# A two-layer graph kernel in fp32r: two node tiles alternate within 256 adjacency columns, and the weights are read with a step of two

### Which function is being tuned?

```python
def reference(x, adj, w):            # x 8192x256, adj 8192x8192, w 256x256, all float32
    h = relu(layernorm(x))
    xw = maximum(sign(h), 0) @ sign(w).T
    x = x + relu(adj @ xw)                                   # first layer
    h = relu(layernorm(x))
    mask = (adj > 0).astype(float32)
    mask = mask / maximum(sqrt(sum(mask * mask, axis=-1, keepdims=True)), 1e-12)
    inc = adj + mask
    return x + (inc @ h) / sum(inc, axis=-1, keepdims=True)  # second layer
```

### What does the change do?

The host packs the 512 columns of a batch's block in another order: within each 256 columns, the nodes of two tiles alternate (tile 0, tile 1, tile 0, ...). The new function `nodes(t)` names the columns of tile t: it starts at `t // 2 * 256 + t % 2` and takes 128 elements with a step of two. Three uses of it in the first layer and its counts, and two in the turning back, replace contiguous slices. In the second layer the adjacency parts stream in the new order, and the copy of the norms into PSUM reads the row of norms in two interleaved runs, so that it stands in the same order as the columns. The elementwise work on the adjacency batches keeps its shapes. The diff also drops empty lines at the top of the file.

```diff
+        def nodes(t, at=0):
+            return bass.DynSlice(at + t // 2 * 2 * P + t % 2, P, step=2)
+
...
-                nc.scalar.activation(norm_ps(q), nrow[:], ACT.Copy).then_inc(nrow_ready, 1)
+                nc.scalar.activation(norm_ps(q).rearrange("p (h e s) -> p h e s", e=P, s=2),
+                                     nrow[:].rearrange("p (h s e) -> p h e s", e=P, s=2),
+                                     ACT.Copy).then_inc(nrow_ready, 1)
...
                 for j in range(JB):
                     for t in range(TILES):
-                        at = j * GW + t * P
-                        mm(acc1(q, t, 0, D + 2), hi[:, b % PARTS, at:at + P], xw[:, JB * b + j, :],
+                        mm(acc1(q, t, 0, D + 2), hi[:, b % PARTS, nodes(t, j * GW)], xw[:, JB * b + j, :],
                            start=b == 0 and j == 0, stop=False, skip_group_check=True)
                 pe.wait_ge(lo_ready, k + 1)
                 for j in range(JB):
                     for t in range(TILES):
-                        at = j * GW + t * P
-                        ins = mm(acc1(q, t, 0, D + 2), lo[:, b % PARTS, at:at + P], xw[:, JB * b + j, :],
+                        ins = mm(acc1(q, t, 0, D + 2), lo[:, b % PARTS, nodes(t, j * GW)], xw[:, JB * b + j, :],
                                  start=False, stop=False, skip_group_check=True)
...
-                    ins = mm(acc1(q, t, D + 2, D + 4), folded[:, t * P:(t + 1) * P], ones[:],
+                    ins = mm(acc1(q, t, D + 2, D + 4), folded[:, nodes(t)], ones[:],
                              start=False, stop=False, skip_group_check=True)
...
# turn_last
                         ins = nc.tensor.transpose(final(t)[:, f * P:(f + 1) * P],
-                                                  turned[:, f, t * P:(t + 1) * P], eye[:])
+                                                  turned[:, f, nodes(t)], eye[:])
...
# turn_back
                         ins = nc.tensor.transpose(acc2(q, t)[:, f * P:(f + 1) * P],
-                                                  turned[:, f, t * P:(t + 1) * P], eye[:])
+                                                  turned[:, f, nodes(t)], eye[:])
...
     packed = np.ascontiguousarray(
-        adj.reshape(N // GW, GW, N // (JB * P), JB, P).transpose(0, 2, 4, 3, 1)).reshape(-1, BATCH)
+        adj.reshape(N // GW, TILES // 2, 2, P, N // (JB * P), JB, P).transpose(0, 4, 6, 5, 1, 3, 2)).reshape(-1, BATCH)
```

### What did one profiled run look like?

One profiled execution on the slowest core, in us unless ns is written; L12 is line 12 of the kernel. 1 busy time (PEld: TensorE's weight loads), 2 busy tenths in 40 slices (PEclk: granted clock), 3 DMA queues, 4 the chain that ended last, 5 costly groups with the idle time before them and its releaser, 6 DMA issues.

```text
span 2451.7 us, 40040 instructions
## 1 busy us (share of the span) xinstructions
PE 2428.0 (99%) x14704; PEld 2169.1 (88%) x14704; DVE 2248.9 (92%) x3648; ACT 1501.8 (61%) x1572; POOL 1255.6 (51%) x540
## 2 busy tenths in 40 slices
PE   7999999999999999999999999999999999999999
PEld 4999999999999999978888888888888888888887
DVE  5999999999999999999999999999999999999996
ACT  5899999999999999844334344334433434433443
POOL 3000000000000000089888898888888888888887
PEclk9999999999999999999999999999999999999999
DMA  7889888888988888987666666666666666656662
GB/s 265 297 294 301 300 300 300 298 300 298 300 299 300 297 299 298 328 295 231 203 202 212 196 214 208 197 218 204 210 206 202 212 196 210 211 197 218 199 206 94
DMA packets 204245, 601.66 MB, mean 245 GB/s; under 512 B 18384, under 2 KB 66832, under 8 KB 204048
## 3 DMA queue, kind: packets, MB, share of 16 engines
q1 hardware_dynamic: 152080, 545.59, 67.1%
q10 hardware_dynamic: 51968, 53.52, 6.7%
HBM read 574.36 MB, written 24.67 MB: 244 GB/s over the span
## 4 chain that ended last, share of the span: by engine, by line
PE 96%; ACT 1%; DVE 1%; DMA 1%; issue 1%; POOL 0%; ACTq 0%; DVEq 0%; SPq 0%; POOLq 0%
PE ps L832 38%; PE ps L778 19%; PE ps L784 19%; PE ps L838 19%; ACT hi_ring L300 1%; PE ps L873 1%; DMA x_group<-x_t 0%; PE ps L738 0%; ACT inc_ring L305 0%; DMA inc_ring<-x_t 0%; PE ps L746 0%; DVE h_group L493 0%; POOL h_lo L283 0%; DVE ps L660 0%; DVE inc_ring L666 0%
## 5 line engine op out<-in xcount | busy, mean ns | idle before, releaser
L289 POOL TENSOR_TENSOR lo_ring<-inc_ring,hi_ring 128x1024 fp32r<-128x1024 f32 x512 | 1233.6, 2411 | 1162.5 <-ACT hi_ring L421 1156.6
L421 ACT ACTIVATE hi_ring<-inc_ring 128x1024 fp32r<-128x1024 f32 x512 | 543.6, 1062 | 838.3 <-PE ps L838 640.3
L832 PE MATMUL ps<-hi_ring,h_high 128*128 128x512 f32 x2044 | 796.8, 390 | 2.1 <-ACT hi_ring L421 2.1
L832 PE MATMUL ps<-hi_ring,xw_and_ones 128*128 128x512 f32 x2044 | 795.4, 389 | 0.0
L666 DVE TENSOR_TENSOR inc_ring<-adj_ring,ps 128x512 f32<-128x512 f32 x1024 | 658.2, 685 | 83.0 <-POOL lo_ring L289 81.2
L501 DVE TENSOR_TENSOR lo_ring<-adj_ring,hi_ring 128x1024 fp32r<-128x1024 f32 x512 | 626.2, 1226 | 55.4 <-ACT hi_ring L300 53.8
L660 DVE SCALAR_TENSOR_TENSOR ps<-adj_ring,ps 128x512 f32<-128x512 f32 x1024 | 659.5, 690 | 0.4 <-DVE ps L559 0.2
L300 ACT ACTIVATE hi_ring<-adj_ring 128x1024 fp32r<-128x1024 f32 x512 | 537.4, 1053 | 69.0 <-PE ps L784 60.9
L778 PE MATMUL ps<-xw_and_ones,hi_ring 128*128 128x258 f32 x4096 | 577.3, 283 | 0.0
L784 PE MATMUL ps<-xw_and_ones,lo_ring 128*128 128x258 f32 x4096 | 573.0, 282 | 0.0
L838 PE MATMUL ps<-lo_ring,h_high 128*128 128x512 f32 x2044 | 547.0, 389 | 0.7 <-POOL lo_ring L289 0.6
(11 more groups left out here) (81 smaller groups left out, 329.2 us busy)
## 6 DMA issues: line engine op xcount, KB each, us to landing
adj_ring<-adj_packed SPq DMA_DIRECT2D x1024, 512.0 KB, 4.4
x_group<-x ACTq DMA_DIRECT2D x16, 512.0 KB, 8.7
x_scratch<-x_group ACTq DMA_DIRECT2D x16, 512.0 KB, 6.6
x_group<-x_scratch ACTq DMA_DIRECT2D x16, 512.0 KB, 5.1
hlo_scratch<-h_lo ACTq DMA_DIRECT2D x15, 512.0 KB, 4.8
out<-x_group ACTq DMA_DIRECT2D x15, 512.0 KB, 5.4
xw_and_ones<-hlo_scratch ACTq DMA_DIRECT2D x7, 1024.0 KB, 10.0
inc_ring<-x_t SPq DMA_DIRECT2D x8, 512.0 KB, 5.2
```

The costliest lines, as they stand in the source:

```text
L289: nc.gpsimd.tensor_tensor(lo[:, s, :], inc[:, s % INCS, :], hi[:, s, :].bitcast(F32), ALU.subtract).then_inc(lo_ready, 1)
L421: nc.scalar.activation(hi[:, b % PARTS, :], inc[:, b % INCS, :], ACT.Copy).then_inc(hi_ready, 1)
L832: mm(acc2_t(q, f), part[:, JB * b + j, at:at + P], hi[:, b % PARTS, j * GW:(j + 1) * GW], start=b == 0 and j == 0 and part is hhi, stop=Fa ...
```

### What were the times without the change?

| | before |
|---|---|
| median of three runs | 2453.26 us (2452.43 to 2453.34) |
| the profiled execution | 2453.39 us, span 2451.7 us |
| granted TensorE clock | 1.00 |
| TensorE matmuls busy | 2428.0 us (99%), 14,704 instructions |
| TensorE weight loads busy | 2169.1 us (88%) |
| VectorE busy | 2248.9 us (92%) |
| ScalarE busy | 1501.8 us (61%) |
| GpSimd busy | 1255.6 us (51%) |
| chain of waits: TensorE's share | 96%, of it the first layer's two matmul lines (778 and 784) 19% each |

### What was expected?

The prediction took TensorE to bound the first layer, so the sum was 8,192 times any move of the 120 ns matmul interval, copies and turning back being negligible. With no move likeliest, it forecast 2,452 us, range 2,412 to 2,462 us.

### Faster or slower?

Run time went up by 0.62%.

| | before | after |
|---|---|---|
| median | 2452.91 us (2452.43 to 2453.34, 4 runs) | 2467.98 us (2467.45 to 2468.69, 4 runs) |
| ratio, 95% interval | | 1.0062 [1.0044, 1.0079] |
| span of the profiled execution | 2451.7 us | 2466.0 us |

The change made the kernel slower, by 15.1 us in the medians and 14.3 us in the spans. TensorE's granted clock is 1.00 from 60 to 2420 us in both traces.

The account below looks back on a forecast made before the run.

Parts of the forecast that it names:

- TensorE sets the pace in the first layer, at 120 ns a matmul: First layer: TensorE never idles ahead of its 8,192 matmuls, which make 983 of the 2,451.7 us.
- nothing moves while the load stays under the interval: First layer's weight loads: overlapped by neighbours, a step of two costs nothing, 2,453 us; likeliest, chance 0.44.
- part of the 12.5 ns of each interval might be the price of the contiguous load: First layer's matmul intervals: a shorter one wins at most 54 us before VectorE limits, 2,399 us; chance of faster 0.34.
- a load which reads half as fast would take over the layer: First layer's loads with a step: at 140 ns an interval, 164 us more, 2,617 us; chance of slower 0.22.
- the loads don't slow at all with two hits: First layer's loads: two float32 hits in a 16-byte line keep full bandwidth by the skill's note; no row showed it.
- the copies and the turning back don't count: Sixteen norms' copies and the turning back: too few; even 0.5 us more a copy is 8 us, off TensorE's path.
- The slower case: First layer: loads with a step become the limit at 140 ns, 164 us more; chance of slower 0.22.

### Why was the prediction wrong: a covered weight load still lengthened the interval?

**The main cause.** The 8,192 fp32r weight loads of the first layer, read with a step of two, raise TensorE's mean interval between matmuls from 120.3 to 121.9 ns. That is 12.9 of the 13.6 us by which the layer grew (985.8 to 999.4 us), and of the 14.3 us by which the span grew. The other 0.7 us of the layer is a spell at the lower clock at its start, in the profiled execution; such spells come with contiguous weights too. With contiguous weights put back in the first layer's two matmul lines alone, and the new packing, norms' copy and turning back kept, the kernel took 2455.12 us against 2453.32 us for the kernel before, measured beside it, and 2467.98 us for the changed one; the layer was back at 980.1 us from the 49th matmul on, where it takes 980.0 us before and 992.9 us after the change.

**That TensorE sets the pace in the first layer, at 120 ns a matmul: right.** Its idle time ahead of these matmuls is 0.0 before and after, and the 1.6 ns on the interval came back in full as the longer layer: 8.2 us for each nanosecond.

**That nothing moves while the load stays under the interval: wrong, and this is the step that failed.** The load did stay under it, as far as its pace shows: behind a short stream of 128 columns, pairs with a step of two follow one another every 117.8 ns (contiguous 111.5 ns), less than the 120.3 ns of the layer. Yet the interval rose by 1.6 ns. Nor did more cover help. With 274 columns streamed in place of 258, the step cost 13.6 us in the layer from the 49th matmul on, no less than the 12.9 us at 258. With TensorE alone on a regular sequence, the step cost nothing behind 274 columns, 6.5 ns behind 512, and behind 258 either nothing or some 3 ns from one stretch to the next. So the interval is not simply the longer of two lengths, the load's and the rest's. How the load's own length gets into it isn't shown; in the kernel it comes to 1.6 ns on average, spread over the ordinary intervals and not over a few stops.

**That part of the 12.5 ns of each interval might be the price of the contiguous load, so that time could be won: nothing was won.** Behind 258 columns no stretch with a step of two was faster than the fastest with contiguous loads, 120.0 ns. With TensorE alone and contiguous loads, the surplus over the bare stream is 12.5 to 13.3 ns at 258 columns, 12.5 at 274 and 13.5 at 512 (column counts over 2.4 GHz, at a granted clock of 1.00). What the surplus consists of, no run shows.

**That a load which reads half as fast would take over the layer: the mechanism is right, but for another step, and its size was set too low.** With a step of two the pace of the loads went up by some 6 ns, not to twice. With a step of four it did double: 234 ns an interval, where the prediction had set 140 ns without a row for it, and 3392.31 us. The Trainium skill, SBUF — State Buffer, section "Door 1: The DMA port swizzle", note on "cachelines", asks for two or more hits in a 16-byte line to keep full bandwidth. The fp32r loads agree in the main: a step of four float32, one hit a line, doubled their interval (111.5 to 234 ns), and a step of two, two hits, kept it within 6%. That the loads don't slow at all with two hits is not borne out: 111.5 became 117.8 ns. The intervals of the transposes do not follow the note either: 109 ns contiguous, 120 with two, 121 with four.

**That the copies and the turning back don't count: right.** 128 transposes at some 10 ns more are 1.3 us. The sixteen copies of the norms grew from 582 to 708 ns each, 2 us in all on ScalarE, and with both kept and only the first layer's weights contiguous the kernel was 1.8 us above the kernel before.

**The range.** The slower case was priced only as a load that takes over the interval, at 164 us; a small cost on each of 8,192 loads was not priced. At 8.2 us for each nanosecond, 1.6 ns, with the 1.3 us of the turning back, was enough to leave a range that ended at 2,462 us.

**What stays open.** Contention with other engines isn't needed for the cost: TensorE alone paid some 3 ns behind 258 columns in two of three stretches, and didn't pay it in one with transfers at 408 GB/s and both other engines busy. But it isn't excluded as a part of the kernel's 1.6 ns. One stretch of contiguous loads behind 274 columns, with transfers and both engines at work, took 130.0 ns in place of the 126.7 ns of TensorE alone. What decides which interval a regular stretch falls into, and why 512 columns cost more than 274, no run settles. Nine stretches of each kind behind 258 columns average 120.6 ns contiguous and 122.2 ns with the step, 1.7 ns apart; that lies near the kernel's 1.6 ns, but that the kernel mixes the same intervals isn't shown.

### What carries over to other kernels?

Where TensorE's interval is the bound and thousands of weight loads hang on it, keep the stationary operand contiguous: a step of two cost 0.6% here although such loads can follow one another faster than the kernel's matmuls did, and a step of four 38%. Multiply even a nanosecond by the count before calling a covered operation free. Measure the loads in the type and instruction of the kernel: the transposes' loads didn't foretell those of the matmuls. And look at the start of a stage for the granted clock before a difference of traces is put down to the change: 0.7 of 13.6 us was the clock's here.

### What did the runs show of the hardware?

- fp32r pairs of load and matmul follow one another at the columns' time plus some 12.5 to 13.5 ns, with contiguous weights and nothing else running: 120.0 to 120.8 ns at 258 columns, 126.7 at 274, 226.9 at 512.
- A regular sequence falls into one of a few intervals and keeps it for the stretch: with a step of two behind 258 columns either 120.0 or 123.3 ns, on the same data and with the same instructions. Contiguous loads do it too: 120.0 or 120.8 ns behind 258 columns, and behind 274 columns 126.7 ns alone and once 130.0 ns beside other engines.
- The interval of a float32 transpose grows from 109 to 120 ns with a step of two and by 1 ns more with a step of four, while that of an fp32r pair behind the same 128 columns grows by 6 ns with a step of two. With a step of four, behind 258 columns, the fp32r pair needs 234.6 ns, about twice as long.
- Behind 258 columns, transfers at 408 GB/s, ScalarE's copies and VectorE's subtractions together left TensorE's interval at 120.0 or 120.8 ns; behind 274 columns, one contiguous stretch with the same company took 130.0 ns against 126.7 ns alone.
- The granted clock fell to its lower level for 3.4 us near the start of the first layer, in the changed kernel during a wait of TensorE of 2.2 us. It did so in the profiled executions of kernels with contiguous weights and with a step alike, and not in that of the kernel before, which has the same wait. With it, eight matmuls took 1.62 us in place of 1.03.
